# Graph layer with residual and norm on one core: the features' loads and the order of work before the first product

## The edit

The features are loaded in 8 loads instead of 12 pieces. Each partition reads four consecutive rows of item_feat, 2 KB in one run (1 KB where two tiles are left), so the tile that TensorE turns holds every fourth item; its turn writes PSUM in groups of 8 columns and ScalarE's copy reads PSUM at a stride, which together put the columns in the order that h needs. SyncE issues quarters 0 and 1 (16 DMAs), ScalarE quarters 2 and 3 (16 DMAs, the first two loads at once, each other load after a copy). Turns and copies go by four tiles, no longer by the parts of h; their PSUM banks, and those of h, are others. 16 turns of the identity stand on TensorE before the first features. The staging buffers of h are four instead of two and lie over the last `high` buffer; VectorE rounds the first 9 split parts of h, ScalarE the other 11. The first adj loads of ScalarE stand after copies 7, 9, 11 and 14 of 21. The two parts of piece 0 and the remainder are turned after parts 20, 22 and 21 of 30 of h, instead of 26 and 28; the first turn of a "D" part no longer waits for all of h. The first product waits for all but one part of h. In block 0 ScalarE issues the next loads behind the rounding instead of ahead of it. The steady blocks do the same work as before.

```diff
...
-EARLY = (26, 28)
-FIRST_LOADS = (12, 17, 21, 25)
+
+
+RUN = 4
+FEAT_LOADS = ((0, 0, 4), (0, 4, 8), (0, 8, 24), (0, 24, 26), (1, 0, 24), (1, 24, 26), (2, 0, 24), (2, 24, 26))
+FEATS_AHEAD = 2
+
+
+EARLY = (20, 22)
+EARLY_LEFT = 21
+FIRST_LOADS = (7, 9, 11, 14)
+ROUND_BY_DVE = 9
+STAGES = 4
+WARM = (10, 6)
...
+    FEATS = [(t, b, min(RUN, WIDTH - b)) for t in range(SECTIONS) for b in range(0, WIDTH, RUN)]
+    PER_SECTION = len(FEATS) // SECTIONS
+    NF = len(FEATS)
+    LAST_FEAT = [t * PER_SECTION + (b + m - 1) // RUN for _, t, b, m in GROUPS]
+    LAST_PART = [max(g for g, (_, t, b, _) in enumerate(GROUPS) if t * PER_SECTION + b // RUN <= j) for j in range(NF)]
...
+        base = -(-nc.sbuf_base // 32) * 32
+        high = [sb(f"high{HIGHS - 1}", [P, PART, G, Q], FP32R)]
+        high = [sb(f"high{s}", [P, PART, G, Q], FP32R) for s in range(HIGHS - 1)] + high
+        stages = nc.alloc_sbuf_tensor_at("stages", [P, STAGES, PART, P], FP32, offset=base)
...
-        FEAT_AT = [FEAT_SLOT * PART * TILE + s * WIDTH * P for s in range(SECTIONS + 1)]
+        FEAT_AT = [SLOTS * PART * TILE - (SECTIONS - s) * WIDTH * P for s in range(SECTIONS + 1)]
...
-        featT = [t[:, 0:PART * P].rearrange("p (b f) -> p b f", f=P) for t in (xT, actT)]
-        featT_ps = [d_ps[:, 2 * ROWS:3 * ROWS], small_ps[:, :]]
-        h_ps = [d_ps[:, s * ROWS:(s + 1) * ROWS] for s in range(2)]
+        featT = (xT, actT)
+        featT_ps = [y_ps[:, :], small_ps[:, :]]
+        h_ps = [t[:, :] for t in acc]
...
+        h_stage = [stages[:, s, :, :] for s in range(STAGES)]
...
+        def wait_h_high(eng, count):
+
+            eng.wait_ge(h_high_by_dve, min(count, ROUND_BY_DVE))
+            if count > ROUND_BY_DVE:
+                eng.wait_ge(h_high_by_act, count - ROUND_BY_DVE)
+
+        def load_feat(eng, load, quarters):
+            s, b0, b1 = FEAT_LOADS[load]
+            run = min(RUN, b1 - b0)
             for q in quarters:
                 row = LEFT + s * COLS + STRIDE * q + Q * b0
-                eng.dma_start(feat[s][Q * q:Q * (q + 1), b0:b0 + nb, :],
-                              item_feat[row:row + Q * nb, :].rearrange("(b j) f -> j b f", j=Q)).then_inc(feat_loaded[k], 16)
+                eng.dma_start(feat[s][Q * q:Q * (q + 1), b0:b1, :].rearrange("j (c r) f -> j c (r f)", r=run),
+                              item_feat[row:row + Q * (b1 - b0), :].rearrange("(c j r) f -> j c (r f)", j=Q, r=run)
+                              ).then_inc(feat_loaded[load], 16)
...
-            for k in range(NPC):
-                load_feat(sp, k, (0, 2, 1, 3))
+            for load in range(len(FEAT_LOADS)):
+                load_feat(sp, load, (0, 1))
...
-                        if isinstance(n, int) and n < 2:
-                            sp.wait_ge(h_low_done, NS)
...
+                wait_h_high(pool, i + 1)
+                nc.gpsimd.tensor_tensor(h_low[:, i, :, :], h_stage[i % STAGES], h_high[:, i, :, :].bitcast(FP32),
...
+            def warm(count):
+
+                for i in range(count):
+                    nc.tensor.transpose(d_ps[:, (i % 2) * P:(i % 2 + 1) * P], ident[:, :], ident[:, :])
+
+            warm(WARM[0])
             pe.wait_ge(w_loaded, 32)
             for w in range(2):
                 last = nc.tensor.transpose(wT_ps[:, w * P:(w + 1) * P], w_nat[:, w, :], ident[:, :])
             last.then_inc(wT_done, 1)
-
-            def turn_feat(g):
-                p, s, b, m = GROUPS[g]
-                wait(pe, featT_copied, g - 1)
-                pe.wait_ge(feat_loaded[PARTS[p][0]], 16 * NQ)
+            warm(WARM[1])
+
+            def turn_feat(j):
+                s, b, m = FEATS[j]
+                wait(pe, featT_copied, j - 1)
+                load = [i for i, (at, lo, hi) in enumerate(FEAT_LOADS) if at == s and lo <= b < hi][0]
+                pe.wait_ge(feat_loaded[load], 16 * NQ)
                 for r in range(m):
-                    last = nc.tensor.transpose(featT_ps[g % 2][:, r * P:(r + 1) * P], feat[s][:, b + r, :], ident[:, :])
+
+                    columns = featT_ps[j % 2][:, r * P:(r + 1) * P].rearrange("p (e q k) -> p q e k", q=NQ, e=m)
+                    last = nc.tensor.transpose(columns, feat[s][:, b + r, :], ident[:, :])
                 last.then_inc(featT_done, 1)
 
             def make_h(g):
-                m = GROUPS[g][3]
-                pe.wait_ge(featT_copied, g + 1)
+                _, s, b, m = GROUPS[g]
+                pe.wait_ge(featT_copied, LAST_FEAT[g] + 1)
                 wait(pe, h_biased, g - 1)
                 for r in range(m):
-                    last = nc.tensor.matmul(h_ps[g % 2][:, r * P:(r + 1) * P], featT[g % 2][:, r, :], wT[:, 0, :],
+                    j = s * PER_SECTION + (b + r) // RUN
+                    at = (b + r) % RUN * P
+                    last = nc.tensor.matmul(h_ps[g % 2][:, r * P:(r + 1) * P], featT[j % 2][:, at:at + P], wT[:, 0, :],
                                             start=True, stop=True)
                 last.then_inc(h_done, 1)
 
-            turn_feat(0)
-            pe.wait_ge(wT_copied, 1)
+            ahead = 0
             for g in range(NP):
-                if g + 1 < NP:
-                    turn_feat(g + 1)
+                while ahead < min(LAST_FEAT[g] + 2, NF):
+                    turn_feat(ahead)
+                    ahead += 1
+                if g == 0:
+                    pe.wait_ge(wT_copied, 1)
                 make_h(g)
...
-                        pe.wait_ge(h_biased, ENDS[k])
+
+                        pe.wait_ge(h_biased, max(ENDS[k], NP - 1))
                         ready = sum(q < ENDS[k] for q in SPLIT)
-                        pe.wait_ge(h_high_done, ready)
+                        wait_h_high(pe, ready)
...
+            for load in range(FEATS_AHEAD):
+                load_feat(act, load, (2, 3))
...
+            def copy_featT(j):
+                m = FEATS[j][2]
+                act.wait_ge(featT_done, j + 1)
+                if j >= 2:
+                    act.wait_ge(h_done, LAST_PART[j - 2] + 1)
+
+                nc.scalar.activation(featT[j % 2][:, 0:m * P].rearrange("p (k r) -> p k r", r=m),
+                                     featT_ps[j % 2][:, 0:m * P].rearrange("p (r k) -> p k r", r=m), ACT.Copy).then_inc(featT_copied, 1)
 
             def split_h(i):
                 act.wait_ge(h_biased, SPLIT[i] + 1)
-                nc.scalar.activation(h_high[:, i, :, :], h_stage[i % 2], ACT.Copy).then_inc(h_high_done, 1)
-
-            for g in range(NP):
-                copy_featT(g)
-                if g >= 2 and g - 2 in SPLIT:
-                    split_h(SPLIT.index(g - 2))
-                if g == 6:
+                nc.scalar.activation(h_high[:, i, :, :], h_stage[i % STAGES], ACT.Copy).then_inc(h_high_by_act, 1)
...
+            halves = ROUND_BY_DVE
+            for j in range(NF):
+                copy_featT(j)
+                while halves < NS and LAST_FEAT[SPLIT[halves]] < j:
+                    split_h(halves)
+                    halves += 1
...
+                if j + FEATS_AHEAD < len(FEAT_LOADS):
+                    load_feat(act, j + FEATS_AHEAD, (2, 3))
+                if j in FIRST_LOADS:
+                    load_piece(act, FIRST_LOADS.index(j), 0, ROWS, (2, 3))
+            for i in range(halves, NS):
+                split_h(i)
...
+                    if last_of_piece and not is_first(n):
+                        load_next(k, row, rows, n)
+                    if is_first(n) and s == HIGHS - 1:
+
+                        act.wait_ge(h_low_done, NS)
+                    high_part(s, rows, n)
...
                     if not last_of_piece:
                         continue
+                    if is_first(n):
+                        load_next(k, row, rows, n)
...
+                    dst = h_stage[i % STAGES]
...
+                if g in SPLIT[:ROUND_BY_DVE]:
+                    dve.wait_ge(h_biased, g + 1)
+                    nc.vector.tensor_copy(h_high[:, i, :, :], dst).then_inc(h_high_by_dve, 1)
...
-                    if is_first(n) and SPLIT.index(p) == ON_DVE[0]:
-                        dve.wait_ge(h_biased, NP)
...
-                    if not (is_first(n) and p < ENDS[0]):
+                    if not (is_first(n) and p < len(EARLY)):
...
                 if g in EARLY:
                     turn_part(EARLY.index(g), ROWS, 0)
-                    if g == EARLY[0]:
-                        turn_left(0, ROWS)
+                if g == EARLY_LEFT:
+                    turn_left(0, ROWS)
...
```

More of the change, by code:

```diff
@@ L93, in gnn_layer @@
     GROUPS = [(p, PIECES[k][0], PIECES[k][1] + lo, hi - lo) for p, (k, _, lo, hi) in enumerate(PARTS)]
-    IN_SECTION = [sum(1 for g in GROUPS if g[1] <= s) for s in range(SECTIONS)]
     assert 0 < LEFT <= Q and NB % 2 == 0 and TAIL % X == 0
@@ L117, in gnn_layer @@
         raw = [sb(f"raw{s}", [P, G, PIECE * Q]) for s in range(RAWS)]
-        high = [sb(f"high{s}", [P, PART, G, Q], FP32R) for s in range(HIGHS)]
```

(85 more changed lines are left out.)

12 lines of the change are left out of this document (5 added, 7 removed).

## What the kernel has to compute

```python
def ref(item_feat, adj, W_item, b_item, W_user, b_user, x):
    h = item_feat @ W_item.T + b_item          # (10000, 128)
    b = x @ W_user.T + b_user
    y = relu(adj @ h + b)                      # adj: (10000, 10000)
    z = x + y
    m, v = z.mean(-1, keepdims=True), z.var(-1, keepdims=True)
    return (z - m) / sqrt(v + 1e-5)
```

## The kernel as it stood

| | before |
|---|---|
| median of 3 runs | 1217.46 us (1216.48 to 1218.2) |
| profiled execution, its own time | 1216.14 us |
| its span in the profile | 1214.2 us |
| TensorE busy | 1189.9 us (98%) |
| GpSimd busy | 1108.2 us (91%) |
| VectorE busy | 1080.0 us (89%) |
| ScalarE busy | 672.8 us (55%) |
| DMA | 416.61 MB, 343 GB/s over the span |

### Profiler output for the unedited kernel

The page is one execution under the profiler, slowest core; times in us unless marked ns, Lnnn a source line. Parts: engine busy times, 40 slices in busy tenths (PEclk is TensorE's granted clock), DMA queues, the critical chain, the costliest instruction groups (busy, mean ns, idle before and its releaser), DMA issues.

```text
span 1214.2 us, 17415 instructions
## 1 busy us (share of the span) xinstructions
PE 1189.9 (98%) x4779; PEld 857.7 (71%) x4779; DVE 1080.0 (89%) x994; ACT 672.8 (55%) x635; POOL 1108.2 (91%) x348
## 2 busy tenths in 40 slices
PE   8899999999999999999999999999999999999996
PEld 7566767676767676767777776767676777776786
DVE  3889989898989898989899898989898989898974
ACT  5554655555555555555555656565555556565643
POOL 4789999999999999999999989898989999999995
PEclk9999999999999999999999999999999999999999
DMA  8999999999999999999999999999999999999983
GB/s 210 346 360 354 361 354 364 351 361 358 356 358 354 356 362 356 354 353 368 350 357 352 366 352 358 348 370 342 369 345 361 350 363 352 359 354 355 351 233 102
DMA packets 513206, 416.61 MB, mean 343 GB/s; under 512 B 16992, under 2 KB 508176, under 8 KB 513180
## 3 DMA queue, kind: packets, MB, share of 16 engines
q1 hardware_dynamic: 261636, 210.92, 54.3%
q10 hardware_dynamic: 251544, 205.37, 51.7%
HBM read 411.10 MB, written 5.12 MB: 343 GB/s over the span
## 4 chain that ended last, share of the span: by engine, by line
PE 52%; POOL 26%; issue 13%; DVE 3%; SPq 2%; ACT 1%; ACTq 1%; DMA 1%; POOLq 0%; DVEq 0%
PE acc L388 50%; POOL lows L322 26%; DVE adjT L587 2%; SPq L271 2%; ACTq L279 1%; DMA raw<-in_adj_dram 1%; ACT high L532 1%; PE acc L424 1%; PE y_ps L380 0%; PE xT_ps L371 0%; SPq L279 0%; PE acc L425 0%; DVE lows L593 0%; ACT xy L497 0%; DVE stats L617 0%
## 5 line engine op out<-in xcount | busy, mean ns | idle before, releaser
L322 POOL TENSOR_TENSOR lows<-adjT,high 128x1536 fp32r<-128x1536 f32 (+1 forms) x320 | 1086.9, 3435 | 72.8 <-ACT high L532 72.7
L587 DVE STREAM_TRANSPOSE adjT<-raw 128x1536 f32<-128x1536 f32 (+3 forms) x520 | 737.8, 1465 | 1.0 <-DMA raw<-in_adj_dram 0.3
L532 ACT ACTIVATE high<-adjT 128x1536 fp32r<-128x1536 f32 (+1 forms) x320 | 462.9, 1459 | 469.4 <-issue 187.6
L388 PE MATMUL acc<-high,h_high 128*128 128x512 f32 (+1 forms) x1200 | 544.3, 455 | 1.6 <-ACT high L532 1.6
L388 PE MATMUL acc<-high,h_low 128*128 128x512 f32 (+1 forms) x1200 | 463.5, 387 | 0.0
L388 PE MATMUL acc<-lows,h_high 128*128 128x512 f32 (+1 forms) x1200 | 336.9, 389 | 6.2 <-POOL lows L322 5.8
L388 PE MATMUL acc<-adjT,h_full 128*128 128x512 f32 (+1 forms) x720 | 335.6, 584 | 0.0
L388 PEld LDWEIGHTS acc<-high,h_high 128*128 128x128 f32 x1200 | 226.0, 188 | 88.1 <-issue 43.7
L388 PEld LDWEIGHTS acc<-high,h_low 128*128 128x128 f32 x1200 | 226.2, 189 | 84.5 <-issue 45.5
L388 PEld LDWEIGHTS acc<-lows,h_high 128*128 128x128 f32 x1200 | 221.3, 188 | 61.6 <-POOL lows L322 16.5
L388 PEld LDWEIGHTS acc<-adjT,h_full 128*128 128x128 f32 x720 | 134.3, 190 | 91.1 <-issue 76.3
(11 more groups left out here) (51 smaller groups left out, 245.1 us busy)
## 6 DMA issues: line engine op xcount, KB each, us to landing
raw<-in_adj_dram ACTq DMA_DIRECT2D x228, 448.0 KB, 9.1
raw<-in_adj_dram SPq DMA_DIRECT2D x228, 448.0 KB, 8.8
raw<-in_adj_dram ACTq DMA_DIRECT2D x228, 384.0 KB, 9.3
raw<-in_adj_dram SPq DMA_DIRECT2D x209, 384.0 KB, 9.3
raw<-in_adj_dram SPq DMA_DIRECT2D x19, 416.0 KB, 8.3
xy<-in_x_dram SPq DMA_DIRECT2D x19, 256.0 KB, 8.0
out_dram<-xy ACTq DMA_DIRECT2D x19, 256.0 KB, 8.5
raw<-in_adj_dram SPq DMA_DIRECT2D x12, 252.0 KB, 5.0
```

What stands on the lines that cost most here:

```text
L322: nc.gpsimd.tensor_tensor(lows[:, lo:hi, 0:g, :], adjT[:, lo:hi, 0:g, :], high[s % HIGHS][:, :, 0:g, :].bitcast(FP32), ALU.subtract).then_ ...
L388: return nc.tensor.matmul(total, weights, moving[:, 0:g, :].rearrange("p g i -> p (g i)"), start=first, stop=final)
L532: nc.scalar.activation(high[s % HIGHS][:, :, 0:g, :], source, ACT.Copy).then_inc(high_done, 1)
L587: nc.vector.transpose(dst, raw[k % RAWS][:, 0:g, at + lo * Q:at + hi * Q].rearrange("p g (b i) -> p b g i", i=Q)).then_inc(turned, 1)
```

## On the chip

The kernel now needs 1.1% more time.

The changed kernel takes 1230.53 us (median of 4 runs, 1229.63 to 1231.85) where the kernel before takes 1216.97 us in the same comparison: a ratio of 1.0111, with a 95% interval of 1.0094 to 1.0129. It is 13.6 us slower. The profiled execution took 1230.22 us, its span is 1228.4 us.

A forecast was written before the change was run, and what follows sets the result against it. PE bounds the kernel from 120 us on, so only the stretch before can change. Product start 2.5 us earlier plus 3 us less PE idle gives 5.5 us off 1217.46: 1212.0 us, between 1207.0 and 1217.0.

The forecast's parts named there:

- That only the stretch before the product can change: Whole kernel: PE is busy 119.60 of every 120 us from 120 us on, so only what lies before can change.
- SyncE's issues shrink to 8 us and adj is queued 16 us earlier: Feature loads at the start: 32 of SP's 48 issues go, 16 remain at 0.51 us each; adj should land before needed.
- TensorE stands until about 11 us with 8 tiles done: Start of h: ScalarE's first issue for the third load waits for the first copy, holding PE until about 11 us.
- The other 70 tiles cost 0.36 us each, so h ends at 36 us: Making of h after that wait: 70 tiles at the 0.36 us a tile seen between 10 and 20 us, ending at 36 us.
- Early turns hold TensorE for 1 to 2 us: Before the product: two early turns of adj on VectorE hold PE perhaps 1 to 2 us; product begins near 37.3 us.
- 3 us come back once the product runs, since the pieces are there: Between 40 and 50 us: of 3.48 us PE lacks, the part from late piece and rounding goes; 3 us taken.
- The rival named: Making of h: strided PSUM reads, 8-column writes cost 0.1 us per tile, h 8 us later, 1220 us; chance of slower 0.07.

## Review

### Why the prediction was wrong

The main cause of the 13.6 us: TensorE and VectorE wait for feature and bias loads that land late, because half of every load is now issued by ScalarE, in its program order, while SyncE's queue runs ahead with its own halves and then with adj. In the changed kernel TensorE stands 7.82 us for the third feature load and 3.46 us for the fifth, and the product of adj with h starts at 57.93 us instead of 39.79. With nothing changed but the order and moments of the loads (adj held until the features have landed, the bias and the other small loads of ScalarE ahead, one more feature load at the front) the kernel took 1221.73 us instead of 1230.53: 8.8 of the 13.6 us.

- **That only the stretch before the product can change** was right: from 120 us on PE is busy for 119.75 of 120 us after the change and 119.60 before it.
- **SyncE's issues shrink to 8 us and adj is queued 16 us earlier.** Both came nearly so. The issues took 9.18 us, and SyncE queued adj from 9.97 instead of 25.25 us; ScalarE's half of it, behind the copies, came later than before, at 32.91 instead of 20.23 us. But what was counted as a gain was a cost. Early adj on SyncE's queue made ScalarE's loads late: a load of 0.5 KB, issued at 21.71 us, took 9.6 us to land. When SyncE held adj until the features were there, the same load, issued at 21.75 us, took 4.4 us; adj was issued 21 us later and the kernel took 1225.29 us, 5.2 us less.
- **TensorE stands until about 11 us with 8 tiles done.** This is the first step that failed. The wait was foreseen, for the right load, but it ended at 17.38 us, 6.4 us later. The issue of ScalarE's half (6.54 us) and a usual landing were added up; that SyncE had by then issued its halves of the third to the sixth load, 1.4 MB, wasn't. With ScalarE's halves of five loads at the front TensorE waited 0.52 us for the third load instead of 7.82 (that kernel still took 1227.65 us, as the bias, then behind those loads, landed 11.7 us after its issue). With all quarters issued by SyncE the wait was 5.69 us, until 13.91 us, so by the trace the size of that load, 16 tiles, has a part in it too.
- **The other 70 tiles cost 0.36 us each, so h ends at 36 us.** This is the second, and the larger. From 17.38 us to the product at 57.93 us is 40.6 us for 70 tiles, 0.58 us a tile. The rate was read from a dense stretch of the kernel before and carried over to another structure; that kernel's own mean, turns of adj included, was 0.43 us (33.6 us for 78 tiles, from 6.21 to 39.79 us). 4.5 us of the difference stand in the gap between the ninth and the tenth addition of the bias, 27.33 to 32.84 us, where the fifth load was late (the same two are 1.0 us apart before the change). The rest is a longer step for each part of h: in the kernel with the reordered loads, almost without that wait (0.44 us), the 19 steps from the second to the 21st addition took 22.3 us where they took 18.7 before the change, with TensorE busy for 20.0 us instead of 18.3 and idle for 2.3 us instead of 0.4. A third buffer for the turned features, so that a copy of four tiles needn't wait for a product that reaches into the next four, shortened them to 21.1 us. VectorE's rounding between two additions makes single steps longer (1.11 us against 1.00), but VectorE was idle for 8.6 of those 22.3 us; no run tested what the rounding costs, and the rest of the longer step stays open.
- **Early turns hold TensorE for 1 to 2 us.** The two turns of adj's first piece, which VectorE makes while h is made, stand between the 21st addition and the product in both kernels, and that stretch takes 10.7 us, 10.0 before the change. So 0.6 us more are lost there, less than forecast; how long the turns alone hold TensorE wasn't measured.
- **3 us come back once the product runs, since the pieces are there.** Right in kind and nearly in size: from the product's start to the end the kernel takes 1172.3 us instead of 1176.4, 4.1 us less. TensorE's idle time in the first 62 us of the product fell from 6.15 to 2.58 us, which is most of it.
- **The rival named**, slower copies and turns through a strided read of PSUM and writes in pieces of 8 columns, said 1220 us. The direction was right and the mechanism wrong. The copy of 512 columns takes 0.60 us, 0.15 us a tile, where 384 columns took 0.49, 0.16 us a tile; four turns at full clock take 0.60 us where three took 0.49.

The sum by the additions of the bias: 8.7 us later at the second, 8.8 us more to the 21st, 0.6 us to the product, 4.1 us regained: 14.0 us, as the two profiled executions differ by 14.1.

So the cause is shown for 8.8 of the 13.6 us, by reordering the loads alone; the other 4.8 us are read from traces. What stays open: the best order of loads tried still has the second addition 5.1 us later than before the change, with TensorE idle 3.32 us for the first load and then waiting for the third, which is 16 tiles in one piece where the kernel before had pieces of 6 or 7. Loads of the old size in the new order weren't tried, nor the roundings moved back to ScalarE.

### What to carry to other kernels

Count a load's landing from everything that both queues have issued before it, not from its own issue; a transfer that is split over two issuing engines is as late as its later half, and if that engine issues between pieces of work that wait for such loads, the lateness feeds itself. Prefetching the next stage on the queue that runs ahead can cost the present stage more than it brings. After a structural change (another ring, another group size) take the time of a step from the longest chain in the new order, not from a rate measured in the old one.

### What the runs showed of the hardware

- **One queue that fills one half of the partitions moved little more than half of what two queues with a half each moved.** With adj written to quarters 0 and 1 by SyncE's queue nearly alone, or to quarters 2 and 3 by ScalarE's alone, the engines are busy throughout and move 206 and 204 GB/s; with both queues in the steady blocks 355 to 374. With adj held back, ScalarE's queue alone moved features to quarters 2 and 3 at 213 GB/s, from 22 to 31 us. The Trainium skill, on the page "SBUF — State Buffer", section "Door 1: The DMA port swizzle", has partitions 0 to 63 on 8 of 16 ports, 64 to 127 on the other 8, and gives about 218 GB/s for 8 ports; the trace agrees for adj, at 204 to 206. The Trainium skill, on the page "DMA: Bandwidth & Descriptors", section "Issuing engines are not separate DMA queues", has issues from several engines save only sequencer time. Going by that alone two queues would move no more than one that keeps all engines busy; here two moved 355 to 374 GB/s, and one queue that takes the quarters of the features in the order 0, 2, 1, 3 moved 233. But in these stretches the second queue came with the other half of the partitions, so no run separates queue from partitions. Either way a schedule in which only one of the two moves data, as in this one from 17 to 25 and from 44 to 53 us, loses nearly half of the rate.
- **Runs of 2 KB were no faster than runs of 512 bytes** on one queue with the same order of quarters: 233 against 244 GB/s where the engines were busy throughout.
- **A queue with issued loads can stand while the other moves data.** ScalarE's half of the fifth feature load, issued at 19.87 us behind SyncE's adj, moved nothing until 25 us and landed after 8.9 and 10.4 us; with adj held back the same two DMAs landed after 4.2 and 5.6 us.
- **A DMA issue isn't always 0.45 us.** With adj queued on both queues, a pair of ScalarE's issues stood for 3.58 us instead of 0.9, and the copy behind them came after 3.09 us of idle time.
- **Waits cost the clock too.** After the wait of 7.82 us TensorE's four turns took 1.09 us, and 0.60 us later at full clock; the granted clock was 0.53 between 10 and 20 us and 0.66 between 30 and 35 us, after the second wait. Whatever the 16 turns of the identity at the front brought, the first wait undid it.
